# Second expert layer of a graph and expert network: rows gathered and results scattered by GpSimd beside the experts

## The chip, the cores and the metric

One core of one Trainium2 chip runs the whole network in one launch. The metric is the device time of an execution in microseconds: the median of three runs was 7141.04 us before the change (7140.7 to 7142.67).

## The reference, cut to what matters

The network is two layers over 3125 nodes of 256 floats. Each layer adds to `x` first a graph part and then an expert part:

```python
x = x + _L0_gnn_ref(_layernorm(x), ...)
x = x + _L0_ffn_ref(_layernorm(x), ...)      # 8 experts
x = x + _L1_gnn_ref(_layernorm(x), ...)
x = x + _L1_ffn_ref(_layernorm(x), ...)      # 4 experts
```

The change is in the last line. There an attention over edges gives each node a score for each of 4 experts; the two best (`topk_i`) get softmax weights `w`, and

```python
for ei in range(NUM_EXPERTS):
    g = jnp.where(topk_i == ei, w, 0.0).sum(-1)
    hh = jax.nn.gelu(x @ W1[ei] + b1[ei])        # 256 -> 512
    out = out + g[..., None] * (hh @ W2[ei] + b2[ei])   # 512 -> 256
```

All of it is in float32.

## The kernel before, in words

Nodes are padded to 25 tiles of 128 rows (`g.tiles`); a node lies in one partition of one tile. The kernel is a row of phases. What stands in one `with together(g):` runs side by side; the end of it is a barrier of all engines. Each `@block.<engine>` part appends to that engine's one instruction stream in the order in which the functions are called, so a wait in one function holds whatever a later function of the group puts on the same engine.

The last expert layer runs in these steps.

- `norm_project` makes the normalized rows `y` (25 tiles, VectorE, semaphore `of_x.done`) and projects them; beside it `gat_tables` lets SP wait for its table, store it (L3176) and wait for the landing.
- The attention (`gat_scores`, `segment_softmax`, `gat_sum`) gives `sums`, and `gat_router` with `top2_routes` the two picks of every node.
- `place_tokens` (L1978) gives each of 6400 (pick, node) pairs, 50 turns of 128, a row in a list that is sorted by expert and cut into chunks of 256 rows, each of one expert: `places` [128, 50] says where each pair goes, `owners` which expert a chunk belongs to. There are 28 chunks. GpSimd then scatters the rows of `y` to these places in DRAM, 50 indirect DMAs of 128 rows of 1 KB (L2050), and waits for all.
- `routed_experts` (L2056) works through the 28 chunks. SP loads the chunk's 256 rows with one DMA (L2102), reads the owner, loads that expert's weights (1 MB, L2110 to L2120, three buffers deep) and stores the results of an earlier chunk (L2095). TensorE turns the rows (`turn`), multiplies to the hidden layer (`to_hidden`) and back (`to_out`); ScalarE applies the Gelu; VectorE copies the turned rows (L2203) and adds the bias (L2212). TensorE's order is written out by hand:

```python
turn(0)
turn(1)
to_hidden(0)
for c in range(chunks):
    if c + 1 < chunks:
        to_hidden(c + 1)
    if c + 2 < chunks:
        turn(c + 2)
    to_out(c)
```

- `gather_mixed` (L2224): GpSimd gathers the 50 turns of results back from DRAM by `places` (50 indirect DMAs, L2241) and VectorE adds them, times their share, to the nodes (L2252). `store_nodes` (L3413) stores the nodes after a barrier.

At the very start `clear_tables` (L1900) zeroes the two DRAM tables of sorted rows, one for each expert layer, beside the first sort.

Of the kernel before, what the change touches and what calls it, by code (L numbers as in the profile page):

```python
# [25 lines left out]
P = 128  # L26
# [1951 lines left out]
def place_tokens(g, tag, picks, places, owners, y, slots, row_ready=None):  # L1978
# [27 lines left out]
    @block.vector  # L2006
    def _(dve):
        ch = Chain(dve, chain)
        dve.tensor_copy(hot[:, :, :], picks[:, :, :, :].rearrange("p k t n -> p (k t) n")).then_inc(hot_made, 1)
        ch.step(dve.memset(goes_on[:, :, :], 1.0))  # L2010
        ch.step(dve.memset(goes_on[:, :, 0:1], 0.0))
        dve.wait_ge(counted, 1)
        ch.step(dve.tensor_copy(total[:, :, :], p_total[:, 0:turns * n].rearrange("p (j n) -> p n j", n=n)))
        ch.step(dve.tensor_tensor_scan(incl[:, :, :].rearrange("p n j -> p (n j)"),
                                       goes_on[:, :, :].rearrange("p n j -> p (n j)"),
                                       total[:, :, :].rearrange("p n j -> p (n j)"), 0.0, ALU.mult, ALU.add))
        ch.step(dve.tensor_tensor(total[:, :, :], incl[:, :, :], total[:, :, :], ALU.subtract))
# [12 lines left out]
        ch.step(dve.tensor_reduce(place_f[:, :], total[:, :, :].rearrange("p n j -> p j n"), AX, ALU.add))  # L2030
        dve.tensor_copy(places[:, :], place_f[:, :]).then_inc(placed, 1)
        ch.step(dve.tensor_tensor(passed[:, :, :], g.count_f[0:1, 0:chunks].unsqueeze(2).to_broadcast([1, chunks, n]),
                                  end[0:1, :].unsqueeze(1).to_broadcast([1, chunks, n]), ALU.is_ge))
        ch.step(dve.tensor_reduce(owner_f[:, :], passed[:, :, :], AX, ALU.add))
        ch.step(dve.tensor_scalar(owners[:, :], owner_f[:, :], float(n - 1), None, ALU.min))

    @block.tensor
    def _(pe):
# [2 lines left out]
        pe.matmul(p_rank[:, 0:turns * n], g.before_bf[:, :], flat, start=True, stop=True)  # L2041
        pe.matmul(p_total[:, 0:turns * n], g.ones_bf[:, :], flat, start=True, stop=True).then_inc(counted, 1)

    @block.gpsimd
    def _(pool):
        pool.wait_ge(placed, 1)
        for j in range(turns):
            if row_ready is not None and j < g.tiles:
                pool.wait_ge(row_ready, j + 1)
            pool.indirect_dma_start(out=slots, out_offset=bass.IndirectOffsetOnAxis(ap=places[:, j:j + 1], axis=0),  # L2050
                                    in_=y[:, j % g.tiles, :], in_offset=None).then_inc(moved, 16)
        pool.wait_ge(moved, 16 * turns)


@phase
def routed_experts(g, tag, slots, made, owners, w1, b1, w2, b2, ln_g, ln_b):  # L2056
# [132 lines left out]
    @block.vector  # L2189
    def _(dve):  # L2190
        def widen(c):
            k = c % deep
            dve.wait_ge(s["turned"], c + 1)
            if ln_g is not None:
                dve.wait_ge(loaded[k], per_load * (c // deep + 1))
            if c >= 2:
                dve.wait_ge(s["hid_done"], (c - 1) * pairs)
            for h in range(halves):
                if ln_g is not None:
                    dve.tensor_scalar(xe[:, c % 2, h, :], p_turn[:, h, :], scale[:, k, 0, h:h + 1],  # L2200
                                      scale[:, k, 1, h:h + 1], ALU.mult, ALU.add).then_inc(s["xe_ready"], 1)
# [12 lines left out]

        widen(0)
        widen(1)
        for c in range(chunks):
            if c + 2 < chunks:
                widen(c + 2)
            add_bias(c)  # L2220


@phase
# [1185 lines left out]
        act.activation(std[:, :, :], var[:, :, :], ACT.Sqrt).then_inc(std_ready, 1)  # L3409


@phase
def store_nodes(g, nodes_x, out):  # L3413
    nc = g.nc
    whole = g.nodes // P
    stored = g.sem("out_stored")
    block = g.block
    @block.sync
    def _(sp):
        sp.dma_start(out[0:whole * P, :].rearrange("(t p) d -> p t d", p=P), nodes_x[:, 0:whole, :]).then_inc(  # L3420
            stored, 16)
        sp.dma_start(out[whole * P:g.nodes, :], nodes_x[0:g.nodes - whole * P, whole, :]).then_inc(stored, 16)
        sp.wait_ge(stored, 32)


def build_rest(g, ins, out, hgt, gat, cell):
    nc = g.nc
    padded = g.tiles * P
# [17 lines left out]
    slots1, made1 = table("slots1", [rows1, g.dim]), table("made1", [rows1, g.dim])  # L3446

    node_shape = [P, g.tiles, g.dim]
    x = g.sb("nodes", node_shape)
# [12 lines left out]
    with ExitStack() as own:  # L3462
# [59 lines left out]

    def routed(own, tag, count, slots, made):
        chunks = route_chunks(g, count)
        return (scoped(own, f"{tag}_picks", [P, 2, g.tiles, count]), scoped(own, f"{tag}_shares", [P, 2, g.tiles]),
                own.enter_context(nc.sbuf_tensor(f"{tag}_places", [P, 2 * g.tiles], I32)),
                own.enter_context(nc.sbuf_tensor(f"{tag}_owners", [1, chunks], I32)),
                slots[0:chunks * CHUNK, :], made[0:chunks * CHUNK, :])

    with ExitStack() as own:  # L3530
        count = ins["L0_ffn_Wr"].shape[1]
# [44 lines left out]
    with ExitStack() as own:  # L3576
        edge_memory(g, gat, own)
        derive_edges(g, gat)
        count = ins["L1_ffn_W1"].shape[0]
        picks, shares, places, owners, slots, made = routed(own, "e1", count, slots1, made1)  # L3580
        with ExitStack() as outer:
            y = scoped(outer, "y3", node_shape)
            to_row = scoped(outer, "to_row", [P, g.tiles, gat_heads])
            with ExitStack() as inner:
                feats = scoped(inner, "feats", [P, g.tiles, n_gat])
                with together(g):
                    of_x = Norm(g, "ln4")
                    norm_project(g, "t2", of_x, x, y, ins["L1_ffn_W_gat"], None, feats)
                    gat_tables(g, ins, feats, src_table, to_row)
            with ExitStack() as inner:  # L3590
                att = scoped(inner, "att1", [P, gat_heads, gat.chunks])
                edge_feats = scoped(inner, "edge_feats", [P, gat.chunks, n_gat + gat_heads])
                hots = inner.enter_context(nc.sbuf_tensor("hots", [P, gat.busy, P], BF16))
                sums = scoped(inner, "sums1", [P, g.tiles, n_gat + gat_heads])
                scores = scoped(inner, "scores", [P, g.tiles, count])
                gat_scores(g, gat, src_table, to_row, edge_feats, hots, att)
                segment_softmax(g, gat, att, False)
                gat_sum(g, gat, edge_feats, att, hots, sums)
# [40 lines left out]
```

## Time and profile before

| | |
|---|---|
| median of the runs | 7141.04 us |
| the profiled execution's own time | 7151.33 us |
| its span, first to last instruction | 7149.6 us |
| busy in the span: TensorE, VectorE, ScalarE, GpSimd | 77%, 48%, 25%, 46% |
| TensorE's mean granted clock (1 is 2.4 GHz, 0.5 is 1.2 GHz) | 0.868 |
| mean DMA rate | 83 GB/s |

Times in the rows are counted from the first instruction. The profiled execution is 0.14% longer than the median of the runs. The share of busy time is a mean over dozens of stages with different limits, so the rows that matter are those of the last 400 us, stage by stage.

### The profile page before, as it was taken

What the parts mean: (1) busy time and instruction counts of PE and PEld (TensorE: products, weight loads), DVE (VectorE), ACT (ScalarE), POOL (GpSimd) and SP (SyncE); (2) the same over time, 40 slices, a digit from 0 to 9 for tenths busy, and PEclk for the clock granted to TensorE, in tenths of its full rate; (3) what the DMA queues carried; (4) which work ended last, traced back from release to release, by engine and by line L of the source; (5) the groups of instructions that cost most, each with busy time, mean ns of one, the idle gap of its engine ahead of it and who ended that gap; (6) DMA issues with size and microseconds to landing.
All of it is one profiled execution on the core that took longest, in us unless ns stands there. A gap on an engine that the chain in (4) does not pass through costs nothing. (4 is left out here: it accounts for less than half of the span.)

```text
span 7149.6 us, 89121 instructions
## 1 busy us (share of the span) xinstructions
PE 5479.3 (77%) x24263; PEld 3286.3 (46%) x24271; DVE 3443.4 (48%) x8768; ACT 1814.7 (25%) x3395; POOL 3313.4 (46%) x3954
## 2 busy tenths in 40 slices
PE   7658757967736783994666899999999999766365
PEld 1124223433323333884223566666666665644254
DVE  7842983257787753115998333333333332344312
ACT  0001001112214421221776223232322223122111
POOL 3776877767777764766720624700000000077112
PEclk9779879989969995997997999999999999755587
DMA  3023002334423412764004522222222221111055
GB/s 112 16 58 97 1 2 77 94 110 131 131 40 100 119 36 81 198 190 111 12 1 159 119 79 93 83 84 82 87 88 88 83 81 62 34 8 8 13 185 164
DMA packets 511129, 592.86 MB, mean 83 GB/s; under 512 B 179281, under 2 KB 429852, under 8 KB 510844
## 3 DMA queue, kind: packets, MB, share of 16 engines
q1 hardware_dynamic: 394428, 445.71, 20.0%
q0 software_dynamic: 116416, 143.55, 8.7%
q8 instruction: 155, 2.54, 0.2%
q14 instruction: 130, 1.06, 0.1%
HBM read 398.49 MB, written 187.14 MB: 82 GB/s over the span
## 5 line engine op out<-in xcount | busy, mean ns | idle before, releaser
L2818 PE MATMUL gg_p_all<-gg_edges,gg_tail 128*128 128x384 bf16 (+2 forms) x2700 | 842.1, 313 | 0.0
L3026 DVE SCALAR_TENSOR_TENSOR gg_gates<-gg_into,gg_per_edge,gg_p_all 128x384 f32<-128x384 uint16 (+2 forms) x216 | 124.0, 576 | 1086.6 <-PE gg_p_all L2846 1086.6
L2818 PE MATMUL gg_p_all<-gg_edges,nodes 128*128 128x384 bf16 (+2 forms) x2700 | 602.6, 313 | 34.2 <-DMA gg_much_rows<-row_table,gg_who 29.3
L2818 PE MATMUL gg_p_all<-gg_edges,gg_main 128*128 128x384 bf16 (+2 forms) x2700 | 600.2, 312 | 24.9 <-DMA gg_much_rows<-row_table,gg_who 24.9
L3216 POOL DMA_INDIRECT gs_from_rows<-src_table,gat_src_row x312 | 294.6, 944 | 484.2 <-SPq L133 389.4
L2890 ACT CAST gg_edges<-gg_packed 128x3200 bf16<-128x3200 uint16 x150 | 427.9, 2853 | 225.3 <-DMA gg_packed<-cell_counts 225.3
L486 POOL DMA_INDIRECT hgt_once<-hgt_scatter_what,hgt_scatter_at x392 | 406.7, 1037 | 118.7 <-issue 88.9
L1182 POOL DMA_INDIRECT hs_keys<-kv_table,hgt_key_row x416 | 394.1, 947 | 144.8 <-issue 79.2
L486 POOL DMA_INDIRECT hgt_sorted<-hgt_scatter_what,hgt_scatter_at x392 | 405.2, 1034 | 118.9 <-issue 89.1
L3092 POOL DMA_INDIRECT gg_main<-row_table,gg_who x3 | 2.9, 951 | 931.3 <-DMA row_table<-gg_tail 931.3
L2441 PE MATMUL ce_p_cell<-ce_hot_at,e_picks 128*128 128x512 f16 (+1 forms) x1280 | 245.0, 318 | 239.6 <-DVE ce_hot_at L2386 169.8
L2846 PE MATMUL gg_p_all<-gg_message,gg_w 128*128 128x384 f32 (+2 forms) x1296 | 398.7, 458 | 18.5 <-ACT gg_message L2898 18.5
L2837 PE MATMUL gg_p_all<-state,gg_w 128*128 128x384 f32 (+2 forms) x1296 | 396.3, 456 | 1.1 <-DVE gg_move L3033 1.1
L1597 PE MATMUL ha_p_sum<-ha_weighted,ha_hot 128*128 128x258 f32 x832 | 292.0, 455 | 127.9 <-DVE ha_weighted L1543 105.3
L2906 ACT ACTIVATE gg_gates<-gg_gates,gg_b_both 128x384 f32<-128x384 f32 (+2 forms) x216 | 125.6, 584 | 997.5 <-DVE gg_gates L3026 997.5
L524 POOL DMA_INDIRECT gat_once<-gat_scatter_what,gat_scatter_at x288 | 299.9, 1041 | 126.6 <-issue 66.4
L1502 POOL DMA_INDIRECT ha_values<-kv_table,hgt_src_row x314 | 310.9, 990 | 101.9 <-issue 63.7
L1123 PE MATMUL hq_p_rows<-q,hq_hot_t 128*128 x832 | 322.3, 475 | 38.2 <-issue 26.3
L2818 PEld LDWEIGHTS gg_p_all<-gg_edges,nodes 128*128 128x128 bf16 x2700 | 262.2, 98 | 188.6 <-DMA gg_much_rows<-row_table,gg_who 30.4
L2818 PEld LDWEIGHTS gg_p_all<-gg_edges,gg_main 128*128 128x128 bf16 x2700 | 261.6, 98 | 177.6 <-DMA gg_much_rows<-row_table,gg_who 26.0
L2148 PE MATMUL e_p_hid<-e_xe,e_w 128*128 128x256 f32 x1472 | 331.8, 383 | 2.2 <-DMA e_b<-in_L_ffn_b_dram 2.2
L2818 PEld LDWEIGHTS gg_p_all<-gg_edges,gg_tail 128*128 128x128 bf16 x2700 | 265.2, 98 | 142.0 <-issue 4.2
(597 smaller groups left out, 11446.4 us busy)
## 6 DMA issues: line engine op xcount, KB each, us to landing
gg_packed<-cell_counts SPq DMA_DIRECT2D x150, 800.0 KB
e_w<-in_L_ffn_W_dram SPq DMA_DIRECT2D x64, 1024.0 KB
kv_table<-hp_kr SPq DMA_DIRECT2D x50, 1024.0 KB
e_w<-in_L_ffn_W_dram SPq DMA_DIRECT2D x56, 512.0 KB, 4.3
cell_counts<-cell_acc SPq DMA_DIRECT2D x5, 4000.0 KB
row_table<-nodes SPq DMA_DIRECT2D x42, 384.0 KB
row_table<-gg_tail SPq DMA_DIRECT2D x84, 192.0 KB
row_table<-gg_main SPq DMA_DIRECT2D x42, 384.0 KB
```

The source lines that it names most:

```text
L486: pool.indirect_dma_start(out=out_dram, out_offset=bass.IndirectOffsetOnAxis(ap=at[:, b:b + 1], axis=0), in_=what[:, b:b + 1], in_offset=N ...
L524: pool.indirect_dma_start(out=out_dram, out_offset=bass.IndirectOffsetOnAxis(ap=at[:, b:b + 1], axis=0), in_=what[:, b:b + 1], in_offset=N ...
L1123: pe.matmul(p_rows[:, k % 2:k % 2 + 1, 0:width], hot_t[:, k % deep, :], values[:, bass.ds(tile, 1), :], start=True, stop=True).then_inc(fo ...
L1182: pool.indirect_dma_start(out=keys[:, at:at + 2, :].rearrange("p k d -> p (k d)") if both else keys[:, at, :], out_offset=None, in_=kv_tab ...
L1502: pool.indirect_dma_start(out=values[:, b, :], out_offset=None, in_=by_value, in_offset=bass.IndirectOffsetOnAxis(ap=e.src_row[:, c:c + 1] ...
L1597: pe.matmul(p_sum[:, b, 0:wide], hot[:, b, :], weighted[:, b, :], start=True, stop=True).then_inc(summed, 1)
L2148: mm = pe.matmul(p_hid[:, (c * pairs + m // 2) % 4, m % 2, :], w1_sb[:, k, h, m * P:(m + 1) * P], xe[:, c % 2, h, :], start=h == 0, stop=h ...
L2818: pe.matmul(p_all[:, half, 0:n], part_of(step, t, part)[:, half * P:(half + 1) * P], edges[:, turn % 2, t, 0:n], start=t == 0 and part == ...
L2837: pe.matmul(p_all[:, bank, 0:n], w[:, h, col + k * P:col + (k + 1) * P], state[:, h, own], start=h == 0, stop=bank == NH and h == halves - 1)
L2846: mm = pe.matmul(p_all[:, bank, 0:n], w[:, h, col + k * P:col + (k + 1) * P], message[:, h, 0:n], start=bank == NX and h == 0, stop=h == h ...
L2890: act.copy(edges[:, turn % 2, :, j * P:(j + 1) * P], packed[:, n % deep, :, :]).then_inc(s["spread"], 1)
L3216: pool.indirect_dma_start(out=from_rows[:, c % SLOTS, :], out_offset=None, in_=src_table, in_offset=bass.IndirectOffsetOnAxis(ap=e.src_row ...
```

## The change: what it does

- The sorted copy of the rows in DRAM goes, and with it the zeroing of its table. `save_rows` stores the 25 tiles of `y` as they are, in five DMAs of SP (640 KB each), in the group of `norm_project` and `gat_tables`, behind the latter's store on SP.
- `place_tokens` is called without a table, so its GpSimd part goes. `list_slots`, a new function of the same group, inverts `places` on the chip: with one-hot products on TensorE (50 matmuls into one PSUM tile) it makes, for each of the 28 * 256 slots, the row of `y` that the slot asks for (`asker`) and the row of the result table that it answers to (`answer`; an empty slot gets a row that nobody reads).
- `listed_experts` is `routed_experts` with the rows and results taken off SP: GpSimd gathers each chunk's rows by `asker` (two indirect DMAs of 128 rows) into three buffers, and scatters each chunk's results by `answer` (two more), so that they lie in the order of the nodes. TensorE, ScalarE and VectorE do what they did.
- `mix_rows` loads the results with ten plain DMAs of 640 KB, lets VectorE add them as before, and stores the nodes in five pieces and a rest, without a barrier between.

The core of the diff:

```diff
 place_tokens:
         dve.tensor_copy(places[:, :], place_f[:, :]).then_inc(placed, 1)
+        dve.wait_ge(placed, 1)
...
+    if slots is None:
+        return
...
+def list_slots(g, tag, places, asker, answer):
...
+    pieces = 5
+    step = turns // pieces
...
+        ch.inc(dve.tensor_scalar(low_i[:, :], places[:, :], P - 1, None, ALU.bitwise_and))
+        ch.step(dve.tensor_scalar(high_i[:, :], places[:, :], 7, None, ALU.logical_shift_right))
+        ch.inc(dve.tensor_copy(low[:, :], low_i[:, :]))
+        ch.inc(dve.tensor_copy(high[:, :], high_i[:, :]))
+        dve.wait_ge(lane_done, 1)
+        ch.step(dve.tensor_copy(lane[:, :], p_lane[:, 0:1]))
...
+        shape = [P, turns, cols]
+        ch.step(dve.tensor_tensor(high_hot[:, :, :], high[:, :].unsqueeze(2).to_broadcast(shape),
+                                  g.count_bf[:, 0:cols].unsqueeze(1).to_broadcast(shape), ALU.is_equal))
+        dve.tensor_scalar(marked[:, :, 0, :], high_hot[:, :, :], lane[:, 0:1], None, ALU.mult).then_inc(marked_ready, 1)
+        dve.tensor_tensor(marked[:, :, 1, :], high_hot[:, :, :],
+                          g.count_bf[:, 1:turns + 1].unsqueeze(2).to_broadcast(shape), ALU.mult).then_inc(
+                              marked_ready, 1)
+        for k in range(pieces):
+            some = slice(k * step, (k + 1) * step)
+            wide = [P, step, P]
+            dve.tensor_tensor(low_hot[:, some, :], low[:, some].unsqueeze(2).to_broadcast(wide),
+                              g.count_bf[:, 0:P].unsqueeze(1).to_broadcast(wide), ALU.is_equal).then_inc(low_ready, 1)
+        dve.wait_ge(listed, 1)
...
+        for j in range(turns):
+            if j % step == 0:
+                pe.wait_ge(low_ready, j // step + 1)
+            mm = pe.matmul(p_list[:, 0:2 * cols], low_hot[:, j, :], marked[:, j, :, :].rearrange("p k c -> p (k c)"),
+                           start=j == 0, stop=j == turns - 1)
...
+def save_rows(g, tag, y, table, ready):
...
+        for t in range(0, g.tiles, step):
+            sp.wait_ge(ready, t + step)
+            sp.dma_start(table[t * P:(t + step) * P, :].rearrange("(t p) d -> p t d", p=P),
+                         y[:, t:t + step, :]).then_inc(saved, 16)
+        sp.wait_ge(saved, 16 * (g.tiles // step))
...
+def listed_experts(g, tag, table, made, asker, answer, owners, w1, b1, w2, b2, ln_g, ln_b):
...
+    held = 3
+    rows = sb("rows", [P, held, subs, dim])
...
+        def fetch(c):
+            if c >= held:
+                pool.wait_ge(s["turned"], c - held + 1)
+            for j in range(subs):
+                at = c * subs + j
+                pool.indirect_dma_start(
+                    out=rows[:, c % held, j, :], out_offset=None, in_=table,
+                    in_offset=bass.IndirectOffsetOnAxis(ap=asker[:, at:at + 1], axis=0)).then_inc(rows_in[c % held], 16)
+
+        for c in range(held):
+            fetch(c)
+        for c in range(chunks):
+            for j in range(subs):
+                at = c * subs + j
+                pool.wait_ge(s["out_ready"], at + 1)
+                pool.indirect_dma_start(
+                    out=made, out_offset=bass.IndirectOffsetOnAxis(ap=answer[:, at:at + 1], axis=0),
+                    in_=outs[:, c % 2, j, :], in_offset=None).then_inc(stored[c % 2], 16)
+            if c + held < chunks:
+                fetch(c + held)
...
+def mix_rows(g, tag, made, shares, nodes_x, out):
+
+    step = 5
...
+        for b in range(pieces):
+            tiles = slice(b * step, (b + 1) * step)
+            for k in range(2):
+                sp.dma_start(rows[:, k, tiles, :], by_pick[:, k, tiles, :]).then_inc(got[b], 16)
+        for b in range(pieces):
+            since, until = b * step, min((b + 1) * step, whole)
+            sp.wait_ge(mixed, 2 * until)
+            sp.dma_start(out[since * P:until * P, :].rearrange("(t p) d -> p t d", p=P),
+                         nodes_x[:, since:until, :]).then_inc(stored, 16)
+        sp.wait_ge(mixed, 2 * g.tiles)
+        sp.dma_start(out[whole * P:g.nodes, :], nodes_x[0:g.nodes - whole * P, whole, :]).then_inc(stored, 16)
...
 build_rest:
-            clear_tables(g, "clear", (slots0, slots1))
+            clear_tables(g, "clear", (slots0,))
...
                     gat_tables(g, ins, feats, src_table, to_row)
+                    save_rows(g, "sy", y, asked1, of_x.done)
...
-                    place_tokens(g, "pl1", picks, places, owners, y, slots)
-        routed_experts(g, "e1", slots, made, owners, ins["L1_ffn_W1"], ins["L1_ffn_b1"], ins["L1_ffn_W2"],
-                       ins["L1_ffn_b2"], None, None)
-        gather_mixed(g, "mx1", made, places, shares, x)
-    store_nodes(g, x, out)
+                    place_tokens(g, "pl1", picks, places, owners, y, None)
+                    list_slots(g, "li1", places, asker, answer)
+        listed_experts(g, "e1", asked1, made, asker, answer, owners, ins["L1_ffn_W1"], ins["L1_ffn_b1"],
+                       ins["L1_ffn_W2"], ins["L1_ffn_b2"], None, None)
+        mix_rows(g, "mx1", made, shares, x, out)
```

## Rows read from the trace of the kernel before

**Rows 1.** Windows by stage: length, busy us (count) of each engine, PEclk, DMA share, GB/s

```profile
6770.30:6840.20 69.90, 0.00 (x0) 0.00 (x0) 0.37 (x2) 0.00 (x0) 48.55 (x50) 0.50 0.23 94
...
6862.30:7064.40 202.10, 199.44 (x967) 173.57 (x965) 43.47 (x108) 44.44 (x106) 0.00 (x0) 1.00 0.70 213
7064.40:7135.30 70.90, 0.00 (x0) 0.00 (x0) 24.23 (x50) 0.00 (x0) 47.33 (x50) 0.53 0.33 96
```

**Rows 2.** Groups by line from 6700 us on: count, busy us, mean ns, idle before

```profile
L2241 POOL DMA_INDIRECT mx_rows<-made,e_places x50 | 47.3, 947 | 249.3 <-PEq L133 234.4 <-issue 14.9
L2252 DVE SCALAR_TENSOR_TENSOR nodes<-mx_rows,e_shares,nodes 128x256 f32<-128x256 f32 x50 | 24.2, 485 | 44.1 <-DMA mx_rows<-made,e_places 44.1
```

**Rows 3.** Timeline at the hand-overs between stages: start, duration, engine, line

```profile
6746.43 1.38 DVE L3325 TENSOR_TENSOR sums<-sums,gu_p_sum 128x500 f32<-128x500 f32 x2
6748.72 0.33 SPq L3373 DMA_DIRECT2D gr_par<-in_L_ffn_b_gat_dram  x1
...
6769.85 0.19 DVE L2031 CAST e_places<-pl_place_f 128x50 int32<-128x50 f32 x1
...
6770.32 1.01 POOL L2050 DMA_INDIRECT slots<-y,e_places  x1 [147.67 <-DVE e_places L2031]
6770.54 0.17 DVE L2035 TENSOR_SCALAR e_owners<-pl_owner_f 1x28 int32<-1x28 f32 x1
...
6832.82 0.97 POOL L2050 DMA_INDIRECT slots<-y,e_places  x1 [0.30 <-issue]
6840.23 0.38 SPq L2102 DMA_DIRECT2D e_rows<-slots  x1
...
7063.94 0.42 DVE L2212 TENSOR_TENSOR e_outs<-e_p_out,e_b 128x256 f32<-128x256 f32 x1 [1.25 <-PE e_p_out L2161]
...
7135.71 4.80 SPq L3422 DMA_DIRECT2D out_dram<-nodes  x1
```

**Rows 4.** Windows of the final store and of an earlier 3.2 MB load (columns of rows 1)

```profile
7138.00:7144.00 6.00, 0.00 (x0) 0.00 (x0) 0.00 (x0) 0.00 (x0) 0.00 (x0) 0.50 1.04 348
6125.00:6130.00 5.00, 5.00 (x27) 4.43 (x26) 0.49 (x2) 0.73 (x2) 0.00 (x0) 1.00 0.99 316
```

**Rows 5.** Groups of VectorE by form: count, busy us, mean ns, idle before

```profile
L2386 DVE TENSOR_SCALAR ce_hot_at<-cell_place,cell_at 128x640 f16<-128x640 f16 x640 | 242.3, 404 | 0.0
...
L293 DVE TENSOR_TENSOR hgt_rank_hot<-hgt_rank_digit,count_bf 128x804 bf16<-128x804 bf16 x132 | 125.6, 995 | 2.1 <-DVE hgt_place L360 1.7
```

**Rows 6.** Timeline of TensorE in `gat_sum`

```profile
6725.03 0.60 PE L3349 MATMUL gu_p_sum<-gu_parts,hots 128*128 128x60 bf16 x4 [0.28 <-issue]
```

**Rows 7.** Timeline of one chunk of the experts

```profile
7001.34 0.42 DVE L2212 TENSOR_TENSOR e_outs<-e_p_out,e_b 128x256 f32<-128x256 f32 x1 [1.24 <-PE e_p_out L2161]
...
7004.38 0.57 PEld L2136 LDWEIGHTS e_p_turn<-ident,e_rows 128*128 128x128 f32 x4
...
7008.69 0.42 DVE L2212 TENSOR_TENSOR e_outs<-e_p_out,e_b 128x256 f32<-128x256 f32 x1 [1.25 <-PE e_p_out L2161]
```

**Rows 8.** DMA issues: count, median us to landing; windows 7066:7149, 2033:2140, 2830:3290

```profile
mx_rows<-made,e_places POOLq DMA_INDIRECT x50, 2.7
...
cell_sorted<-cell_scatter_what,cell_scatter_at POOLq DMA_INDIRECT x40, 2.1
...
cell_sorted<-cell_scatter_what,cell_scatter_at POOLq DMA_INDIRECT x162, 4.5
```

**Rows 9.** Window of the weight loads in the chunk of rows 7 (columns of rows 1)

```profile
7002.60:7006.80 4.20, 4.20 (x23) 3.69 (x23) 0.76 (x2) 1.68 (x4) 0.00 (x0) 1.00 0.94 258
```

**Rows 10.** Windows of two stalls of TensorE and what follows them (columns of rows 1)

```profile
5798.10:5802.50 4.40, 0.03 (x1) 0.00 (x0) 1.26 (x4) 3.07 (x2) 0.00 (x0) 1.00 0.00 0
5802.50:5806.00 3.50, 3.48 (x12) 3.48 (x13) 0.81 (x2) 0.70 (x2) 0.00 (x0) 0.51 0.75 236
4323.30:4326.10 2.80, 0.04 (x1) 0.04 (x1) 1.24 (x4) 2.71 (x2) 0.00 (x0) 1.00 0.00 0
4326.10:4330.00 3.90, 3.90 (x25) 3.07 (x26) 1.97 (x5) 1.34 (x3) 0.00 (x0) 1.00 0.80 254
```

More of the change, by code:

```diff
@@ L2052, in _, with sb @@
         pool.wait_ge(moved, 16 * turns)
+@phase
+def list_slots(g, tag, places, asker, answer):
+    nc = g.nc
+    turns, cols = places.shape[1], asker.shape[1]
+    pieces = 5
+    step = turns // pieces
+    trash = turns * P
+    assert turns % pieces == 0 and turns < P and 2 * cols <= 512
+    ctx = g.scope
+    def sb(name, shape, dt=F32):
+        return ctx.enter_context(nc.sbuf_tensor(f"{tag}_{name}", shape, dt))
+    low_i, high_i = sb("low_i", [P, turns], I32), sb("high_i", [P, turns], I32)
+    low, high = sb("low", [P, turns], BF16), sb("high", [P, turns], BF16)
+    lane = sb("lane", [P, 1])
+    after_lane = sb("after_lane", [P, 1])
+    trash_row = sb("trash_row", [P, cols])
+    low_hot = sb("low_hot", [P, turns, P], BF16)
+    high_hot = sb("high_hot", [P, turns, cols], BF16)
+    marked = sb("marked", [P, turns, 2, cols], BF16)
+    turn_of, row_of = sb("turn_of", [P, cols]), sb("row_of", [P, cols])
+    second, empty = sb("second", [P, cols]), sb("empty", [P, cols])
+    p_lane = ctx.enter_context(nc.psum_tensor(f"{tag}_p_lane", [P, 512], F32))
+    p_list = ctx.enter_context(nc.psum_tensor(f"{tag}_p_list", [P, 512], F32))
+    chain, lane_done = g.sem(f"{tag}_chain"), g.sem(f"{tag}_lane_done")
+    marked_ready, low_ready, listed = g.sem(f"{tag}_marked"), g.sem(f"{tag}_low_ready"), g.sem(f"{tag}_listed")
+    block = g.block
+    @block.vector
+    def _(dve):
+        ch = Chain(dve, chain)
+        ch.inc(dve.tensor_scalar(low_i[:, :], places[:, :], P - 1, None, ALU.bitwise_and))
[4 more added lines that the diff above has]
+        ch.step(dve.tensor_copy(lane[:, :], p_lane[:, 0:1]))
+        ch.step(dve.tensor_scalar(after_lane[:, :], lane[:, :], float(trash + P), None, ALU.add))
+        ch.inc(dve.tensor_scalar(trash_row[:, :], g.count_f[:, 0:cols], float(P), after_lane[:, 0:1], ALU.mult, ALU.add))
+        shape = [P, turns, cols]
[11 more added lines that the diff above has]
+        dve.wait_ge(listed, 1)
+        ch.step(dve.tensor_copy(turn_of[:, :], p_list[:, cols:2 * cols]))
+        ch.inc(dve.scalar_tensor_tensor(out=row_of[:, :], in0=turn_of[:, :], scalar=float(P), in1=p_list[:, 0:cols],
+                                        op0=ALU.mult, op1=ALU.add))
+        ch.inc(dve.tensor_scalar(second[:, :], turn_of[:, :], float(g.tiles + 1), float(-g.tiles * P), ALU.is_ge,
+                                 ALU.mult))
+        ch.step(dve.scalar_tensor_tensor(out=empty[:, :], in0=turn_of[:, :], scalar=0.0, in1=trash_row[:, :],
+                                         op0=ALU.is_equal, op1=ALU.mult))
+        ch.inc(dve.scalar_tensor_tensor(out=second[:, :], in0=row_of[:, :], scalar=float(-P), in1=second[:, :],
+                                        op0=ALU.add, op1=ALU.add))
+        ch.inc(dve.scalar_tensor_tensor(out=answer[:, :], in0=row_of[:, :], scalar=float(-P), in1=empty[:, :],
+                                        op0=ALU.add, op1=ALU.add))
+        ch.wait()
+        ch.step(dve.tensor_scalar(asker[:, :], second[:, :], 0.0, None, ALU.max))
+    @block.tensor
+    def _(pe):
+        pe.matmul(p_lane[:, 0:1], g.before_bf[:, :], g.ones_bf[:, 0:1], start=True, stop=True).then_inc(lane_done, 1)
+        pe.wait_ge(marked_ready, 2)
+        for j in range(turns):
[3 more added lines that the diff above has]
+                           start=j == 0, stop=j == turns - 1)
+        mm.then_inc(listed, 1)
@@ L2055, in routed_experts, with _ @@
+@phase
+def save_rows(g, tag, y, table, ready):
+    step = 5
+    saved = g.sem(f"{tag}_saved")
+    block = g.block
+    @block.sync
+    def _(sp):
+        for t in range(0, g.tiles, step):
[3 more added lines that the diff above has]
+        sp.wait_ge(saved, 16 * (g.tiles // step))
 @phase
@@ new lines, in mix_rows, with _ @@
+@phase
+def mix_rows(g, tag, made, shares, nodes_x, out):
+    step = 5
+    pieces = g.tiles // step
+    whole = g.nodes // P
+    rows = g.scope.enter_context(g.nc.sbuf_tensor(f"{tag}_rows", [P, 2, g.tiles, g.dim], F32))
+    by_pick = made[0:2 * g.tiles * P, :].rearrange("(k t p) d -> p k t d", k=2, p=P)
+    got = [g.sem(f"{tag}_got{b}") for b in range(pieces)]
+    mixed, stored = g.sem(f"{tag}_mixed"), g.sem(f"{tag}_stored")
+    assert g.tiles % step == 0 and whole == g.tiles - 1
+    block = g.block
+    @block.sync
+    def _(sp):
+        for b in range(pieces):
+            tiles = slice(b * step, (b + 1) * step)
+            for k in range(2):
+                sp.dma_start(rows[:, k, tiles, :], by_pick[:, k, tiles, :]).then_inc(got[b], 16)
[6 more added lines that the diff above has]
+        sp.dma_start(out[whole * P:g.nodes, :], nodes_x[0:g.nodes - whole * P, whole, :]).then_inc(stored, 16)
+        sp.wait_ge(stored, 16 * (pieces + 1))
+    @block.vector
+    def _(dve):
+        for t in range(g.tiles):
+            if t % step == 0:
+                dve.wait_ge(got[t // step], 32)
+            for k in range(2):
+                if k:
+                    dve.wait_ge(mixed, 2 * t + 1)
+                dve.scalar_tensor_tensor(out=nodes_x[:, t, :], in0=rows[:, k, t, :], scalar=shares[:, k, t:t + 1],
+                                         in1=nodes_x[:, t, :], op0=ALU.mult, op1=ALU.add).then_inc(mixed, 1)
@@ L3409, in _ @@
         act.activation(std[:, :, :], var[:, :, :], ACT.Sqrt).then_inc(std_ready, 1)
[L3412 to L3423, printed above, removed]
 def build_rest(g, ins, out, hgt, gat, cell):
@@ L3524, in routed @@
         chunks = route_chunks(g, count)
+        slots, made = (slots[0:chunks * CHUNK, :], made[0:chunks * CHUNK, :]) if slots is not None else (None, made)
         return (scoped(own, f"{tag}_picks", [P, 2, g.tiles, count]), scoped(own, f"{tag}_shares", [P, 2, g.tiles]),
@@ L3527, in routed @@
                 own.enter_context(nc.sbuf_tensor(f"{tag}_owners", [1, chunks], I32)),
-                slots[0:chunks * CHUNK, :], made[0:chunks * CHUNK, :])
+                slots, made)
     with ExitStack() as own:
@@ L3579, in build_rest @@
         count = ins["L1_ffn_W1"].shape[0]
-        picks, shares, places, owners, slots, made = routed(own, "e1", count, slots1, made1)
+        picks, shares, places, owners, _, made = routed(own, "e1", count, None, made1)
+        cols = owners.shape[1] * CHUNK // P
+        asker, answer = (own.enter_context(nc.sbuf_tensor(f"e1_{name}", [P, cols], I32)) for name in ("asker", "answer"))
         with ExitStack() as outer:
@@ L3589, in build_rest @@
                     gat_tables(g, ins, feats, src_table, to_row)
+                    save_rows(g, "sy", y, asked1, of_x.done)
             with ExitStack() as inner:
-                att = scoped(inner, "att1", [P, gat_heads, gat.chunks])
-                edge_feats = scoped(inner, "edge_feats", [P, gat.chunks, n_gat + gat_heads])
-                hots = inner.enter_context(nc.sbuf_tensor("hots", [P, gat.busy, P], BF16))
                 sums = scoped(inner, "sums1", [P, g.tiles, n_gat + gat_heads])
                 scores = scoped(inner, "scores", [P, g.tiles, count])
-                gat_scores(g, gat, src_table, to_row, edge_feats, hots, att)
-                segment_softmax(g, gat, att, False)
-                gat_sum(g, gat, edge_feats, att, hots, sums)
+                with ExitStack() as edges:
+                    att = scoped(edges, "att1", [P, gat_heads, gat.chunks])
+                    edge_feats = scoped(edges, "edge_feats", [P, gat.chunks, n_gat + gat_heads])
+                    hots = edges.enter_context(nc.sbuf_tensor("hots", [P, gat.busy, P], BF16))
+                    gat_scores(g, gat, src_table, to_row, edge_feats, hots, att)
+                    segment_softmax(g, gat, att, False)
+                    gat_sum(g, gat, edge_feats, att, hots, sums)
                 with together(g):
```

139 lines of the change are left out of this document (138 added, 1 removed).

## The prediction

> **What bounds the kernel now.** I first read the busy shares of the page and set them aside: 77% for TensorE is a mean over stages. The windows by stage show the three that the change touches [rows 1]. From 6770.3 to 6840.2 only GpSimd works: 50 scatters, 69.9 us in which nothing else can run. From 6862.3 to 7064.4 TensorE is busy 199.4 of 202.1 us at the full clock: the experts are bound by TensorE, and whatever makes it wait there lengthens the kernel. From 7064.4 on only GpSimd's 50 gathers and VectorE's 50 additions run, then the store. The groups by line say which of these two sets the pace: a gather takes 947 ns and 0.30 us pass before the next, 1.25 us in all, while an addition takes 485 ns and VectorE waited 44.1 us for the gathers [rows 2]. So two serial stages of GpSimd stand around one stage of TensorE. The change removes the former two and puts GpSimd's indirect DMAs beside the latter. The sum is made against the profiled execution (7151.33 us, span 7149.6), which is 0.14% above the median of 7141.04; I carry the difference over to the median.
>
> **The rows stored (`save_rows`).** SP comes to it after the landing of `gat_tables`' store, when VectorE is done, so nothing covers it. 3.28 MB at the 348 GB/s of the final store [rows 4] is 9.4 us; the fixed part is at most the 2.1 us of a small DMA [rows 8]: **+11.5 us**, bounds 10 and 14.
>
> **The scatter before the experts.** It goes, and the list comes. Before, VectorE ended with the owners at 6770.71 and SP began the experts at 6840.23 [rows 3]: 69.5 us. After, VectorE works on. Seven small operations cost some 0.2 us each as the owners' row does [rows 3]: 1.4. `high_hot` and the second half of `marked` have 2800 elements a partition; the like one-hot took 995 ns for 804, 1.24 ns each [rows 5]: 3.5 us each. The first half of `marked` is a tensor by a scalar, 404 ns for 640 [rows 5]: 1.8. A piece of `low_hot` has 1280 elements, 1.6 us, and TensorE then needs ten matmuls for it; four of 60 columns took 0.60 us [rows 6], and I take 0.2 us for one of 112, so the 50 end 11.6 us after `low_hot` starts. The last eight operations: 1.9. That is 23.7; the fixed part of an instruction is counted several times in the long ones, so I take 22, between 19 and 25. No GpSimd work closes this group any more, and such a hand-over took 0.9 us (6747.81 to 6748.72) [rows 3]. 22 + 0.9 - 69.5 = **-46.6 us**. The added wait for `placed` holds VectorE for its own last result alone, well under 0.1 us.
>
> **The start of the experts.** SP issues no row loads and so its weights sooner; GpSimd needs six gathers of 1.25 us. Both lie beside the weights of three chunks, which the first products wait for in any case: 0, bounds -3 and +3.
>
> **The results.** Before, from VectorE's last addition of the bias (7064.36) to the end of the span: 85.2 us [rows 3]. After: GpSimd wakes 0.28 us after VectorE (6770.04 to 6770.32), and a phase that ends with an indirect DMA is followed 7.4 us after that DMA's start (6832.82 to 6840.23) [rows 3]. The first 1.31 MB arrive at 316 GB/s [rows 4] after 4.1 us and 1.5 us of latency; the next loads come faster than VectorE uses them, as 50 additions of 485 ns [rows 2] and a gap take 25.8 us and all 6.55 MB take 20.7. Four of the stores lie beside the additions; the rest of 53 rows took SP 4.80 us [rows 3], and the closing barrier half a microsecond more. 0.3 + 7.4 + 5.6 + 25.8 + 5.3 = 44.4, so **-40.8 us**, bounds -44 and -36 (loads at the 213 GB/s of the experts' stage [rows 1]). GpSimd's gathers of this stage are gone with it.
>
> **The clearing** of the second table drops seven SP DMAs in the first 50 us, beside a sort that no SP transfer holds up: 0.
>
> These parts sum to 11.5 - 46.6 - 40.8 = **-75.9 us**.
>
> **The experts' loop.** Here the change adds a wait. GpSimd works in order: it fetches chunk c+3 only behind both scatters of chunk c, and the second scatter waits for VectorE's addition after `to_out(c)`. TensorE wants those rows in its next iteration, with only `to_hidden(c+2)` between. One chunk shows the room [rows 7]: the addition starts at 7001.34, the next `turn` at 7004.38, so rows that land within 3.04 us of the addition's start cost nothing. The chain is: addition 0.42, wake-up of GpSimd 0.28 [rows 3], second scatter 0.97 + 0.30 [rows 3], first gather 1.25 [rows 2], second gather until landing 2.7 [rows 8]: 5.92 us. TensorE waits the difference, **2.88 us**, and everything behind it in its queue, `to_out(c+1)` above all, waits too; that `to_out` starts the next chain, so the delay is paid in every chunk and never recovered. In the iterations that turn chunks 3 to 27 that is 25 times.
>
> Two costs come on top that no row shows directly. *Landing under load.* SP issues a chunk's weights at the same addition, and from 1.3 to 5.5 us behind it the DMA engines are 94% busy [rows 9]; scatter and gathers fall into that. An indirect DMA landed after 2.1 us in a quiet stage and 4.5 in the first layer's expert stage [rows 8]. Bounds 0 and 2.4; I take 1.2, since the last gather moves its data near the end of that stretch. *The clock.* After a stall of 4.4 us TensorE ran its next 3.5 us at a granted clock of 0.51, near 1.2 GHz; after one of 2.8 us it stayed at 2.4 [rows 10]. A stall of some 4 us will sometimes cost half of such a stretch: bounds 0 and 1.7 per chunk, I take 0.5.
>
> 2.88 + 1.2 + 0.5 = 4.58 us, times 25: **+114.5 us**. With -75.9 the sum is +38.6: **7180 us**, 0.5% slower. The point at which gain and loss meet is 75.9 / 25 = 3.04 us per chunk.
>
> A rule of the Trainium skill speaks for a smaller delay (DMA: Bandwidth & Descriptors, Queues, rings and completion order): each DMA engine takes turns between the queues packet by packet. By it a gather would wait for a packet of the weights and not for their whole transfer, and the sum would be that of the second rival. The two landings of rows 8 do not bear that out.
>
> **The rivals.**
> *No stall, faster.* If the rows land within the 3.04 us, because the gathers leave GpSimd's queue sooner than I take it, the loop keeps its 7.35 us per chunk (7001.34 to 7008.69) [rows 7] and the kernel takes 7141 - 76 = **7065 us**. For it: GpSimd has 5.1 us of work in 7.35. Against it: the two gathers stand behind the scatter in one in-order queue, and 2.7 us of landing alone nearly fill the room. It decides where the chain falls below 3.04. Chance 0.12.
> *The bare chain, no difference.* Neither load nor clock adds anything: 25 times 2.88 is 72 us against 75.9, **7137 us**. For it: the last gather's data come when most of the weights are in. Chance 0.20.
> *The clock falls in every chunk.* Then `turn` and `to_out`, 4.31 us up to the addition [rows 7], take twice that, and a chunk loses 2.88 + 1.2 + 4.3 = 8.4 us: 210 - 76 = +134, **7275 us**. For it: the 0.51 behind the stall of 4.4 us; against it: the stretch there lasted 3.5 us, not a whole chunk. The Trainium skill (TensorE: Matmul & The Clock Gate, Loop structure matters more than you think) has this as the bad loop: a DMA wait before each burst of matmuls lets the clock fall. The stalls of rows 10 agree with it for the longer one. Chance 0.10.
>
> **How the numbers follow.** The forecast, a stall paid per chunk with some load and some clock, has 0.58 and by itself spans 7160 to 7240 (3.7 to 7.0 us per chunk). The rivals hold 0.12, 0.20 and 0.10. The range takes in the second and the lower part of the third, with 9 us of doubt in the fixed parts below 7137: 7128 to 7255; it leaves out the first and the upper part of the third. About 0.2% (14 us) is what a measurement of this kernel can tell from no change: faster 0.12, same 0.20, slower 0.68.
>
> **What would show it.** In the profile after: an idle TensorE of 3 to 5 us before `e_p_turn` in each chunk, released by the DMA of the gathered rows, and a chunk period near 12 us; GpSimd idle between; DMA shares of the loop below 0.70; some of the windows at a lower clock. The list should end some 22 us after the owners, the results 44 us after the last addition, and the attention start 11.5 us later. The prediction is wrong if `turn` is not released by those gathers, or if the period is still 7.35 us.

## The result and the profile after

The changed kernel takes **7213.0 us** (median of 4 runs, 7205.86 to 7217.49) against 7140.87 for the kernel before on the same chip (4 runs, 7135.53 to 7142.67): a ratio of 1.0099, 95% interval 1.0083 to 1.0115. It is 72 us slower. The forecast was 7180 with a range of 7128 to 7255. The profiled execution took 7215.1 us, its span 7213.3.

The windows by stage of the kernel after (columns as in [rows 1]), for the rows stored, the list, the 25 chunks from the first chunk's second addition to the 26th's, the closing of the experts and the results:

```profile
6226.70:6237.80 11.10, 0.00 (x0) 0.00 (x0) 0.00 (x0) 0.00 (x0) 0.00 (x0) 0.50 0.89 295
6776.80:6794.60 17.80, 5.55 (x50) 4.39 (x50) 16.14 (x22) 0.00 (x0) 0.00 (x0) 0.50 0.00 1
...
6824.10:7154.40 330.30, 233.86 (x901) 192.09 (x900) 40.05 (x100) 41.91 (x100) 98.30 (x100) 0.84 0.42 130
7165.20:7178.00 12.80, 0.00 (x0) 0.00 (x0) 0.00 (x1) 0.00 (x0) 0.97 (x1) 0.69 0.06 20
7178.00:7213.30 35.30, 0.00 (x0) 0.00 (x0) 22.11 (x50) 0.00 (x0) 0.00 (x0) 0.50 0.84 276
```

The third row is where the time went: the same 25 chunks in the kernel before are

```profile
6866.10:7053.60 187.50, 185.34 (x902) 161.44 (x901) 40.18 (x101) 42.01 (x100) 0.00 (x0) 1.00 0.74 227
```

So a chunk went from 7.50 to 13.21 us. TensorE has the same 900 products, but it is busy 48.5 us longer, at a granted clock of 0.84 instead of 1.00, and idle for 96.4 us. The chain of waits of the kernel after, over its window, says what it idles for (engine, line, released by: us in total, times, longest); GpSimd, whose rows it waits for, itself waits 216.4 us for VectorE's additions:

```profile
POOL made L2397 <- DVE e_outs L2489: 216.4, 50, 8.6
...
PE e_p_turn L2413 <- DMA e_rows<-asked,e_asker: 96.4, 25, 4.6
```

And the groups by line give the rest, first before, then after (count, busy us, mean ns, idle before):

```profile
L2161 PE MATMUL e_p_out<-e_w,e_hid 128*128 128x256 f32 x400 | 90.5, 380 | 0.0
...
L2136 PE MATMUL e_p_turn<-ident,e_rows 128*128 128x128 f32 x100 | 15.0, 273 | 0.0
```

```profile
L2438 PE MATMUL e_p_out<-e_w,e_hid 128*128 128x256 f32 x400 | 131.4, 502 | 0.0
L2425 PE MATMUL e_p_hid<-e_xe,e_w 128*128 128x256 f32 x401 | 90.8, 379 | 0.0
...
L2413 PE MATMUL e_p_turn<-ident,e_rows 128*128 128x128 f32 x100 | 20.7, 342 | 96.4 <-DMA e_rows<-asked,e_asker 96.4
```

`e_p_hid` is as fast as before; `to_out` lost 40.9 us and `turn` 5.7. The wait (96.4) and these (46.6) make 143.0 us, and the 25 chunks grew by 142.9 from addition to addition: **3.86 us of stall and 1.86 of slower products in each**. One chunk shows how (timeline of the kernel after; it answers to [rows 7]):

```profile
6905.52 0.42 DVE L2489 TENSOR_TENSOR e_outs<-e_p_out,e_b 128x256 f32<-128x256 f32 x1 [1.49 <-PE e_p_out L2438]
6905.66 0.38 SPq L2368 DMA_DIRECT2D e_w<-in_L_ffn_W_dram  x1
...
6906.22 0.99 POOL L2397 DMA_INDIRECT made<-e_outs,e_answer  x1 [0.91 <-DVE e_outs L2489]
...
6907.52 0.98 POOL L2387 DMA_INDIRECT e_rows<-asked,e_asker  x1 [0.30 <-issue]
...
6908.80 0.96 POOL L2387 DMA_INDIRECT e_rows<-asked,e_asker  x1 [0.30 <-issue]
...
6912.76 0.66 PE L2413 MATMUL e_p_turn<-ident,e_rows 128*128 128x128 f32 x4 [3.82 <-DMA e_rows<-asked,e_asker]
...
6913.25 5.31 PE L2438 MATMUL e_p_out<-e_w,e_hid 128*128 128x256 f32 x16
...
6918.60 0.42 DVE L2489 TENSOR_TENSOR e_outs<-e_p_out,e_b 128x256 f32<-128x256 f32 x1 [2.06 <-PE e_p_out L2438]
```

The second gather starts 3.28 us behind the second addition, and the next `turn` comes 7.24 behind it, 3.96 after that gather (7.27 and 4.00 in the mean of 25). Then `to_out` takes 5.31 us where it took 3.62. The windows of this stretch show the clock (columns as in [rows 1]):

```profile
6908.90:6912.70 3.80, 0.04 (x1) 0.00 (x0) 0.00 (x0) 0.84 (x2) 0.86 (x1) 1.00 0.85 286
6912.80:6914.00 1.20, 1.20 (x8) 1.12 (x9) 0.55 (x2) 0.00 (x0) 0.00 (x0) 1.00 0.00 0
...
6915.00:6916.30 1.30, 1.30 (x5) 1.03 (x4) 0.19 (x1) 0.00 (x0) 0.00 (x0) 0.50 0.06 13
```

Through the stall the clock is still at its upper level (2.4 GHz); it falls to 1.2 some 1.4 us after TensorE has begun again, inside `to_out`. Of the 25 chunks 22 lost 1.7 to 2.8 us in this way; three, after stalls of 3.53 to 3.58 us, lost nothing. The length alone does not decide it: five other stalls of 3.39 to 3.55 us cost 2.7 to 2.8 us each, the longest (4.61) 1.7.

The hand-overs of the kernel after (start, duration; they answer to [rows 3]):

```profile
6220.14 0.38 SPq L3492 DMA_DIRECT2D src_table<-gt_from_row  x1
6226.70 5.05 SPq L2148 DMA_DIRECT2D asked<-y  x5
6238.68 0.23 DVE L3558 CAST gd_ident<-ident 128x128 bf16<-128x128 f32 x1 [18.62 <-PEq L138]
...
6776.58 0.17 DVE L2036 TENSOR_SCALAR e_owners<-pl_owner_f 1x28 int32<-1x28 f32 x1
...
6794.38 0.19 DVE L2124 TENSOR_SCALAR e_asker<-li_second 128x56 int32<-128x56 f32 x1
...
6796.49 0.40 SPq L2368 DMA_DIRECT2D e_w<-in_L_ffn_W_dram  x1
...
7164.78 0.42 DVE L2489 TENSOR_TENSOR e_outs<-e_p_out,e_b 128x256 f32<-128x256 f32 x1 [1.25 <-PE e_p_out L2438]
7165.48 0.97 POOL L2397 DMA_INDIRECT made<-e_outs,e_answer  x1 [0.70 <-DVE e_outs L2489]
7178.06 13.61 SPq L2517 DMA_DIRECT2D mx_rows<-made  x10
```

With these the two profiled spans, 63.7 us apart, add up. From the store of `src_table` to the attention's first instruction: 18.54 us, where the same two instructions of the kernel before are 7.62 apart:

```profile
6224.98 0.38 SPq L3176 DMA_DIRECT2D src_table<-gt_from_row  x1
6232.60 0.23 DVE L3242 CAST gd_ident<-ident 128x128 bf16<-128x128 f32 x1 [7.71 <-PEq L138]
```

That is +10.9. From the owners to SP's first load of the experts: 19.74 against 69.52, -49.8. From there to the first chunk's second addition +1.7, the 25 chunks +142.9, from the end of the last addition to the end of the span 48.1 against 85.2, -37.1. The sum is +68.6; the stages ahead of `src_table` happened to be 4.8 us shorter in this execution. Nothing of the change but the clearing lies there, and that in the first 50 us, while most of the 4.8 arose between 2675 and 3290 us.

### The profile page after: what moved, and what is told of

Same layout as the page of the kernel before. It is cut to its first block and busy times, and to the rows that moved or that the text cites. A ratio compares the mean times of both kernels' runs of the same rounds, so it can differ in the third digit from the quotient of the medians.

```text
span 7213.3 us, 89172 instructions
## 1 busy us (share of the span) xinstructions
PE 5543.2 (77%) x24321; PEld 3326.8 (46%) x24322; DVE 3459.5 (48%) x8790; ACT 1814.8 (25%) x3395; POOL 3333.2 (46%) x3966
## 5 line engine op out<-in xcount | busy, mean ns | idle before, releaser
L486 POOL DMA_INDIRECT gat_sorted<-gat_scatter_what,gat_scatter_at x288 | 288.4, 1001 | 87.5 <-issue 63.6
```

The lines of the kernel that those rows point to most:

```text
L486: pool.indirect_dma_start(out=out_dram, out_offset=bass.IndirectOffsetOnAxis(ap=at[:, b:b + 1], axis=0), in_=what[:, b:b + 1], in_offset=N ...
```

## The experiments

Each kernel is the changed one with the edit shown. Ratios are to runs of the kernel before on the same chip, where the changed kernel stands at 1.0099; the kernel before took 7149.3 us beside e1 to e4 and 7142.29 beside e5 to e7. "The wait" is the time from the second addition to the next `turn`: 3.41 us before, 7.27 after (means of 25); "the products" run from that `turn` to the next second addition: 4.09 and 5.94.

**e1: the gathers ahead of the scatters.**

```diff
         for c in range(chunks):
+            if c + held < chunks:
+                fetch(c + held)
             for j in range(subs):
...
-            if c + held < chunks:
-                fetch(c + held)
```

> GpSimd issues the two gathers of chunk c+3 ahead of the two scatters of chunk c. In the changed kernel a chunk takes 13.21 us on average, 7.27 from the second addition to the next turn and 5.94 from there to the next second addition (before: 3.41 and 4.09). Theory 1, the in-order queue: the gathers were late only because they stood behind scatters that wait for the addition; they now start some 8 us earlier, turn does not wait for them, the clock stays up, a chunk takes 7.5 us and the kernel 7213 - 25 x 5.7 = about 7070 us. Theory 2, the load: indirect DMAs land late because of the weights, wherever they are issued, and the scatters and gathers in turn slow the weights: a chunk takes 9 us or more, the kernel over 7105. Theory 3, the slower turn and products are not a consequence of the stall: the second part stays near 5.9, a chunk 9.3, the kernel 7115.

Measured: 7083.33 us, ratio **0.9903** (0.9886 to 0.9919); wait 3.63, products 4.09, a chunk 7.72. Its 25 chunks, and TensorE's only waits in them:

```profile
6833.90:7027.10 193.20, 185.15 (x901) 160.89 (x899) 40.11 (x100) 42.01 (x100) 96.65 (x99) 1.00 0.72 220
```

```profile
PE e_p_hid L2425 <- DMA e_b<-in_L_ffn_b_dram: 8.0, 5, 2.3
```

Theory 1 holds: the same gathers and scatters beside the same weights cost 0.22 us a chunk once the gathers stand ahead of the wait. `turn` no longer appears among the waits; what remains is 8.0 us for weights, where the kernel before had 2.2.

**e2: the gathers between the two scatters.**

```diff
             for j in range(subs):
+                if j == 1 and c + held < chunks:
+                    fetch(c + held)
```

> The two gathers of chunk c+3 stand between the two scatters of chunk c. The first addition is 1.7 to 2.5 us ahead of the second, so the second gather starts 0.8 to 1.6 us behind the second addition instead of 3.28 and lands 3.95 later: turn waits 1.4 to 2.2 us instead of 3.85. Theory 1a, only a longer stall costs the clock (one of 2.8 us did not, in the kernel before): turn to second addition goes back to 4.1, a chunk takes 9.6, the kernel 7213 - 90 = 7123 us. Theory 1b, each stall costs the same stretch at half the clock: 5.9 stays, a chunk takes 10.7 to 11.4, the kernel 7150 to 7168. If it was the load and not the queue's order, turn still waits some 3.8 us and the kernel stays within 10 us of 7213.

Measured: 7206.11 us, ratio 1.0075 (1.0059 to 1.0092); wait 6.82, products 5.84. The stall of 1.4 to 2.2 us from which both forms of theory 1 start did not come about: `turn` still waited 3.40, and 18 of 25 chunks fell in clock. The last sentence, on the load, comes nearest. One chunk (timeline):

```profile
6971.58 0.42 DVE L2489 TENSOR_TENSOR e_outs<-e_p_out,e_b 128x256 f32<-128x256 f32 x1 [1.31 <-PE e_p_out L2438]
...
6973.13 0.96 POOL L2387 DMA_INDIRECT e_rows<-asked,e_asker  x1 [0.30 <-issue]
...
6978.24 0.66 PE L2413 MATMUL e_p_turn<-ident,e_rows 128*128 128x128 f32 x4 [3.24 <-DMA e_rows<-asked,e_asker]
```

The second gather starts 1.55 us behind the addition, 1.7 earlier than in the changed kernel, but `turn` comes 5.11 us after it instead of 3.96. In the mean of 25 the gather starts 2.05 us earlier and the wait is 0.45 shorter. So the place in the queue is not the only thing that held the rows back.

**e4: hardly any weights.**

```diff
+            some = slice(0, P) if c < deep else slice(0, 1)
-            sp.dma_start(w1_sb[:, k, :, :], w1[one].rearrange("o (h p) n -> p (o h) n", p=P)).then_inc(loaded[k], 16)
+            sp.dma_start(w1_sb[some, k, :, :], w1[one].rearrange("o (h p) n -> p (o h) n", p=P)[some]).then_inc(loaded[k], 16)
```

and the same for `w2`.

> The weights of the experts are loaded for the first three chunks only; for the others one partition of each is loaded, so the products go on with the weights of an earlier chunk (another expert at times). Load theory: the second gather lands 3.95 us after its start because it falls into the weights; without them it lands after some 2.7, turn waits 2.6 instead of 3.85, a chunk takes 12.0 and the kernel 7213 - 31 = 7182 us, less if the shorter stall spares the clock. Rival: a landing of 3.95 us is what two gathers behind a scatter take anyway: a chunk stays near 13.2 and the kernel within 8 us of 7213.

Measured: 7191.2 us, ratio 1.0057 (1.004 to 1.0073); wait 6.75, products 5.40, a chunk 12.15. The biases, 130 KB a chunk, are still loaded. The time is 9 us above the load theory's 7182, its make-up is not as expected: the wait fell by 0.5 us, not 1.2, and the products gave the other 0.5, since 15 chunks instead of 22 fell in clock.

**e5: both edits at once.**

> Both edits at once: the gathers of chunk c+3 between the scatters of chunk c, and the weights loaded for the first three chunks only (for the others one partition of each, so the products go on with the weights of an earlier chunk). Each alone took only 0.45 to 0.5 us from the 7.27 us between the second addition and the next turn. Theory: two limits lie close together, the in-order queue with the gathers' own landing (3.28 + 3.5 us) and the end of the weights' transfers (some 6.7 us); with both gone the second gather starts 0.8 to 1.6 us behind the second addition and lands 3.5 later, so turn comes after 4.3 to 5.1 us and waits 0.9 to 1.7. If so short a stall spares the clock a chunk takes 8.4 to 9.2 us, the kernel 7192 - 25 x 3.3 = 7109 us; if each stall costs the clock, 10.2 to 11 us, 7155. Rival: a third limit holds the rows back (the gathers' own transfers): turn stays at 6.3 us or more and the kernel within 10 us of 7190.

Measured: 7122.82 us, ratio 0.998 (0.997 to 0.9989); wait **5.24**, products 4.40, a chunk 9.64. The wait is a little above the 4.3 to 5.1 expected. Alone the edits took 0.45 and 0.52 us from it, together 2.03. So there are two limits, nearly equal: the gathers' place behind the second scatter, and the weights in transfer. Lifting one shows the other. What the trace of this kernel still has is

```profile
PE e_p_turn L2414 <- DMA e_rows<-asked,e_asker: 45.5, 24, 3.1
```

a mean of 1.8 us over 25 chunks, of which 22 kept the upper clock. What the rows wait for there was not tested; the biases are still loaded beside them.

**e3: TensorE kept busy in the stall**, with products that nobody reads.

```diff
         def turn(c):
+            if c >= held:
+                for i in range(22):
+                    pe.matmul(p_idle[:, 0:P], g.ident[:, :], g.ident[:, :], start=True, stop=True)
             pe.wait_ge(rows_in[c % held], 16 * subs * (c // held + 1))
```

> TensorE runs 22 products of the identity by itself into a spare bank (some 3 us) ahead of its wait for the gathered rows, from chunk 3 on; nothing else is changed, and the rows come as late as before. Theory 1, the stall brings the clock down and costs 1.86 us a chunk on top of the wait: with TensorE busy through most of the stall, turn to second addition goes back to 4.15 us, a chunk takes 7.27 + 4.15 = 11.4, the kernel 7213 - 45 = 7168 us. Rival: turn and products are slow for another reason (the DMAs of that stretch, reads of the memory they share): a chunk stays at 13.2 and the kernel at 7213.

Measured: 7197.65 us, ratio 1.0065 (1.0049 to 1.0082); products **4.10**, wait 8.23. Its groups by line:

```profile
L2411 PE MATMUL e_p_idle<-ident 128*128 128x128 f32 x1100 | 126.9, 275 | 0.0
...
L2442 PE MATMUL e_p_out<-e_w,e_hid 128*128 128x256 f32 x400 | 90.5, 379 | 0.0
L2417 PE MATMUL e_p_turn<-ident,e_rows 128*128 128x128 f32 x100 | 15.3, 275 | 0.9 <-DMA e_rows<-asked,e_asker 0.8
```

`to_out` is back at 90.5 us, to the tenth what it was before: the slow products were the clock's, and the idle TensorE was the clock's reason. But the 22 products took 5.07 us, longer than the stall, and gave half of the gain back.

**e6: the same with 13 products.**

> As the 22 products of the identity, but 13, which at the 0.214 us that each took are 2.8 us and end before the rows land (22 took 4.7 us, longer than the stall, and held turn back by 0.96 us a chunk). Theory: the wait for the rows is as in the changed kernel (7.27 us from the second addition to turn) and the clock stays up (4.1 to 4.15 from turn to the second addition): a chunk takes 11.4, the kernel 7213 - 45 = 7168 us, ratio to before 1.003 to 1.004. Rival: the rest of 0.6 to 1.7 us in which TensorE still idles brings the clock down as before: a chunk stays near 13.2, the ratio near 1.010.

Measured: 7180.94 us, ratio 1.0055 (1.0039 to 1.0072); products 4.42 (21 of 25 chunks at the upper clock), wait 7.74, a chunk 12.16. The 13 products took 3.06 us. The clock part is nearly as expected; the ratio is not, since the rows came 0.47 us later than in the changed kernel. The weights were later too: the last packet of a chunk's weights and biases ended 6.77 us behind the addition against 6.14, and over the chunks it moves with `turn` (correlation 0.98; in the changed kernel 0.55). Why they took longer here stays open.

**e7: three moves.** The gathers as in e1; `save_rows` called ahead of `gat_tables`; and the mixing in one group of phases with the experts:

```diff
-                    gat_tables(g, ins, feats, src_table, to_row)
                     save_rows(g, "sy", y, asked1, of_x.done)
+                    gat_tables(g, ins, feats, src_table, to_row)
...
+        with together(g):
             listed_experts(...)
             mix_rows(...)
...
+        for sem, value in g.last_rows:
+            sp.wait_ge(sem, value)
```

> The changed kernel with three moves: the gathers of chunk c+3 ahead of the scatters of chunk c; the rows stored ahead of the attention's table in SP's queue, so beside the projection; and the mixing in one group of phases with the experts, SP waiting for the scatters' landings and not for GpSimd's closing. Theory: the first gives what it gave alone (ratio 0.9903); the second takes back the 10.9 us that the store adds before the attention; of the third, SP's first load comes some 2.6 us behind the last scatter's start instead of 12.6: 10 us. 7083 - 11 - 10 = 7062 us, ratio 0.9875. Rival for the second: the projection's loads and the store share the DMA engines and the attention starts as late as before; for the third: the loads themselves wait for GpSimd's closing. Then the ratio stays at 0.989 to 0.9903.

Measured: 7054.36 us (4 runs, 7053.72 to 7058.02), ratio **0.988** (0.9863 to 0.9896), the fastest of all here. Its hand-overs:

```profile
6222.70 0.38 SPq L3495 DMA_DIRECT2D src_table<-gt_from_row  x1
6229.70 0.23 DVE L3561 CAST gd_ident<-ident 128x128 bf16<-128x128 f32 x1 [7.09 <-PEq L138]
...
7018.22 0.97 POOL L2399 DMA_INDIRECT made<-e_outs,e_answer  x1 [0.70 <-DVE e_outs L2490]
7020.69 9.98 SPq L2520 DMA_DIRECT2D mx_rows<-made  x8
```

The attention starts 7.0 us after the table's store (18.54 in the changed kernel), and SP's first load of the results stands 2.47 us behind the last scatter's start (12.58). Both moves gave what they were expected to. From the projection's load of its weights to the table's store 45.85 us pass, as in the kernel before, so the rows' store beside it held nothing up. The ratio alone would not show the two moves, as its interval overlaps that of e1; these hand-overs do.

## Why the prediction was right, and where its sum was wrong

**The sign and its cause** are as forecast: a wait of `turn` for the gathered rows, paid in 25 chunks, outweighs what the two removed stages give. e1 shows the cause by taking it away: without that wait the kernel is faster than before, near the 7065 us of the first rival (ratios 0.990 and 0.989), whose condition the changed kernel doesn't meet. In size the forecast gave about half, 39 us of 72. That 7213 lies even in the forecast's own span (7160 to 7240) is in part luck: the room left for the landing under load, up to 2.4 us a chunk, covered a loss of clock above its own bound.

**The mis-sized term is the clock.** The loop was forecast at 25 x 4.58 = 114.5 us and measured 142.9. Of its three parts, the chain and the landing under load were 2.88 + 1.2 = 4.08 us and measured 3.86; the clock was 0.5 and measured 1.86, above even its upper bound of 1.7. [Rows 10] had shown a loss of half of a 3.5 us stretch behind a stall of 4.4 us. I took that for the exception ("sometimes") and priced it at less than a third; it was the rule, in 22 of 25 chunks, and in eight of them the loss was over 2.5 us. 25 x 1.36 is 34 us; the stall, 5.5 us less than forecast, takes a part of that back.

**The stall's size was right, its make-up only in part.** The second gather's start was forecast 3.22 us behind the addition (3.28 measured) and its landing 3.9 later (`turn` came 4.00 later). But the sum added the load to the queue's chain as if the two were in series. e2, e4 and e5 show limits side by side. With either edit alone that sum would have promised more than a microsecond, and got half of one.

The DMA packets show the weights' part directly. In every chunk of the changed kernel the second scatter starts 0.70 us behind the second addition, yet no packet of it or of the two gathers starts before 4.38 us (4.38 to 4.72 over the 25 chunks). By then 71 to 89% of the bytes of the chunk's weights and biases are under way. In e4 the first such packet comes at 2.27 to 2.29. In the chunk shown the queues moved this from 6906.8 to 6909.9, then from there to 6912.5 (queue and kind: packets, MB, busy share of the engines; the software queue is GpSimd's):

```profile
q1 hardware_dynamic: 589, 0.85, 91.9%
...
q1 hardware_dynamic: 883, 0.33, 47.9%
q0 software_dynamic: 144, 0.39, 38.0%
```

The 0.39 MB are that scatter and both gathers, 0.13 each. Why the weights' packets go first no run shows.

The Trainium skill's rule (DMA: Bandwidth & Descriptors, Queues, rings and completion order), by which each DMA engine alternates between its queues packet by packet, was weighed for a smaller delay. The trace does not bear it out here: the first packet behind the second scatter's start came at 4.57 us beside the weights and at 2.28 without them (medians of 25).

**The fixed parts** were forecast at -75.9 and measured at -74.3 with the experts' start:
- The rows stored: 11.5 forecast, 10.9 measured.
- The list and its hand-over: -46.6 forecast, -49.8 measured. The list took 17.8 us, not 22; the hand-over 1.9, not 0.9.
- The results: -40.8 forecast, -37.1 measured. The additions took less (23.0 us against 25.8), but SP's first load came 12.58 us behind the last scatter's start, not the 7.4 read from [rows 3], and the first addition 6.35 behind that load, not 5.6. The 4.80 us taken from [rows 3] were not the price of storing 53 rows: here SP spent 0.30 us on that store. The end came 5.9 us behind the last addition all the same, against 5.3 forecast.
- The start of the experts: 0 forecast within 3, measured +1.7.

**The rivals.** *No stall* and *the bare chain* fell: each chunk waits, with load and clock on top. *The clock falls in every chunk* had its premise nearly right (22 of 25) and its price wrong: it charged the whole of `turn` and `to_out` at half speed, 4.3 us, where a part of them is slow, 1.86. By that measure the forecast and this rival were one case, and 0.10 for the lower clock in most chunks was too little. The Trainium skill (TensorE: Matmul & The Clock Gate, Loop structure matters more than you think) has a long wait for a DMA ahead of every matmul as the loop that goes cold; the 0.50 of the windows agrees with it in 22 of 25 chunks, and e3, without the idle wait, in all.

## What to carry to other kernels

In an in-order queue a prefetch belongs ahead of the waits of the current iteration, as soon as its buffer is free: the same instructions in another order were worth 1.9% here. A stall of TensorE that returns in every iteration can cost more than its length: here 1.86 us of slower products on top of 3.86, and nothing in 22 of the 25 chunks of e5, where it was 1.8. Where a row shows such a loss behind a stall of about that length, price it for most iterations and not as an exception. Where removing one limit gives far less than its own size, look for a second of the same height before dropping the theory, and lift both at once.

## What the runs showed of the hardware

From 24 to 112 indirect DMAs, GpSimd's closing of a phase took longer the more of them it had issued. In the trace of the kernel before, the instruction that closes its part takes 2.02 us after 24 scatters, 3.32 after 40, 4.13 after 50 and 4.63 after 56; after the 112 of the changed experts it takes 9.20, some 0.08 us for each. The forecast's 7.4 us held the 4.13 of 50 scatters, so this is 5.1 of the 5.2 us by which it missed. The count is not the whole rule: in the trace of the kernel before it took 2.78 after 136 scatters and 4.96 after 272, and in the result stage with its 50 gathers, where it begins ahead of the last of them, 11.84. In e7 the 9.20 us are still there, but beside the mixing.

The clock fell while TensorE was already at work again: in the chunk shown it is 1.00 in the stall and for 1.4 us behind it, then 0.50. So the slow products stand apart from the wait that causes them, and in a list by line they look like a slower `to_out`.
